# Pre-LN attention and FP4 FFN on eight cores: another row layout for the score operands, host-side layout of the inputs, and no clearing

## The chip, the cores and the metric

One Trainium2 chip; the program runs on 8 of its cores, each with its own inputs, without any exchange between them. The metric is the device time in microseconds of the slowest core. The median of 3 runs of the kernel before is 145.94 us (145.9 to 146.25).

## What is computed

The input `x` is 1 x 2048 x 128 (float32). The reference, cut to what matters here:

```
y = x + attention(layernorm(x)) ; out = y + ffn(layernorm(y))

attention: 16 heads of 8 dimensions, causal
  q, k, v = split_heads(x @ Wq.T), split_heads(x @ Wkv.T)     q *= 8 ** -0.5
  sim = q @ k.T ; sim = where(causal_mask, -max, sim)
  m = max(sim, -1) ; e = exp(sim - m) ; out = (e @ v) / (sum(e) + 1e-8)
  return out @ Wo.T

ffn: h = silu(fp4(x) @ fp4(w_gate).T) * (fp4(x) @ fp4(w_up).T)
  return fp4(h) @ fp4(w_down).T         inner size 352; fp4 in blocks of 16
```

## The kernel before

Core c owns the tokens c, c + 8, c + 16, ... (256 of the 2048) and computes their output rows. Every core normalises and projects all 2048 key tokens for itself, in four chunks of 512 (`x_keys`, chunks 0 to 3), and its own 256 tokens (`x_own`, block "q"). The blocks in order are q, 0, 1, 2, 3.

**Setup of a block.** SP loads its tokens (`load`, L737 and L740). DVE takes the statistics (L983, L986), POOL the reciprocal root (L801, L803), DVE normalises in tiles of 128 (xn, L993). PE transposes (L1158), ACT copies to SBUF (L902), PE projects with `wa`, which holds Wq, Wk, Wv, Wo (L1164 for q and k, L1168 for v). q is written by DVE with its scale (L1002). A q or k value is then held as a sum of three bf16 parts: part 1 by ACT (L877 for q, L887 for k), the rest by DVE or POOL (L652, L647), part 2 by ACT (L881), part 3 by DVE or POOL (L656). `SPLIT_ON_VEC` says that q and chunks 0 and 1 are DVE's, chunks 2 and 3 POOL's.

**Spreads.** A score is computed as one product over stacked rows: six products of a part of q with a part of k (`Q_PARTS`, `K_PARTS`), 16 rows for each (2 heads x 8 dimensions), 96 rows in all, so that QP and KP hold, for each of 8 pairs of heads, row `16 * product + dimension`. The parts lie on 128 partitions as (head, dimension, pair); a DMA per block and product, a spread, moves one part from its 128 partitions to 16 rows of QP or KP (8 KB for each of these rows). There are 30 spreads of 128 KB: 24 on SP's queue (L751) and 6 on POOL's (L830, `POOL_SPREADS`). `wait_part` (L667) makes each wait for its part, and for the memset that cleared its target.

**Clearing.** The products run over all 128 partitions. POOL sets QP to 0 (`qp_zero`, L807) and each chunk of KP to 1.0 (`ones`, L811). Rows 96 to 98 of QP are later filled with the three parts of minus the row maximum, so that with the ones in KP the second product gives `sim - m` at once; the remaining rows count for nothing, since QP is 0 there.

**Attention.** The work is cut into 8 units (2 segments of 128 own tokens x 4 groups of 4 heads). `score` (L1101, mask L1106): 72 banks of 128 x 512, each reduced to its maximum by DVE (L965, L967); `max` and `max_T` bring the maxima into QP's rows, over PE and ACT (L1174, L921) or over PE, ACT and two DMAs (L1177, L925, L760); `prob` (L1122, mask L1126) computes the scores again transposed and ACT takes the exponential (L867); `pv` (L1146) sums the values. Then come the output projection and the FFN with its FP4 quantisation (`quant`, L705 to L723). `warm` steps (L1071) are products of the identity that nobody reads; they fill idle time of PE.

**Order of the work.** `make_orders` (L372) plans the whole program at build time: greedily, by ready time and `rank` (L337), with an assumed duration for each step and engine (`STAGES`, `stages`) and assumed latencies (`DMA_LATENCY` 1.7). It gives each of the five engines a fixed list of steps, and each engine executes its list in order; semaphores hold it where something is not there yet. Steps of the kinds in `IN_ORDER` keep their order by block. Among steps that can start on an engine at once the lowest rank goes first; the ranks of the setup are

```
RANK = {"score": -5.81, "max": -20.66, "ffn": 6.82, "weights": 41.99,
        "setup": (-4.3, -3.3, -4.0, -17.8, 3.3), "proj_v": 5.9, "ones": 42.09, "pv_lag": -0.43}
```

SP's list begins with the loads x_q, chunks 0, 1, 2, wa (L742), chunk 3, and the FFN weights (L744, L745).

Of the kernel before, what the change touches and what calls it, by code (L numbers as in the profile page):

```python
# [54 lines left out]
STACK = 2 * DH  # L55
MAX_ROW = STACK * len(Q_PARTS)

# [27 lines left out]
def block_no(b):  # L85
    return SETUPS.index(b)
# [45 lines left out]
def on_diagonal(s, kt):  # L132
# [18 lines left out]
    "load": (("sp", LOAD_US),), "load_w": (("sp", LOAD_US),), "load_wf": (("sp", 2 * LOAD_US),),  # L151
    "warm": (("pe", 0.165),), "qp_zero": (("pool", 1.85),), "ones": (("pool", 1.85),),
# [16 lines left out]
IN_ORDER = {"load", "ones", "counts", "ln_stats", "ln_rstd", "ln_norm", "proj", "rest_1", "part_2", "part_3", "max"}  # L169
# [59 lines left out]
def needs(step, eng):  # L229
# [6 lines left out]
    if kind == "load_w":  # L236
        return after("load", 0)
# [13 lines left out]
    if kind == "spread":  # L251
# [4 lines left out]
        return part_there + (after("ones", b) if b != "q" else after("qp_zero"))  # L256
# [80 lines left out]
def rank(step):  # L337
# [23 lines left out]
    if kind == "qp_zero":  # L361
        return RANK["setup"][0] + RANK["ones"]
# [4 lines left out]
    if kind == "ones":  # L367
        return RANK["setup"][block_no(a[0])] + RANK["ones"]
# [95 lines left out]
def bass_preln_attention_fp4_ffn(nc, x_keys, x_own, w_attn, w_gate_up, w_down, out):  # L464
# [21 lines left out]
    with ExitStack() as ctx:  # L486
# [239 lines left out]
        key_view = x_keys.rearrange("(c t p) d -> c p t d", t=TILES, p=P)  # L726
        own_view = x_own.rearrange("(t p) d -> p t d", p=P)
# [538 lines left out]
```

## Time and profile before

| | |
|---|---|
| median of 3 runs, slowest core | 145.94 us (145.9 to 146.25) |
| profiled execution, first to last instruction of core 3, the slowest | 144.1 us |
| the same of the other cores | 139.8 to 144.0 us |
| busy share: PE, DVE, ACT, POOL | 90%, 71%, 44%, 35% |
| chain that ended last: PE, DVE, DMA | 73%, 11%, 11% |
| DMA queues: SP's, POOL's | 5.28 MB, 0.79 MB |
| read from HBM | 1.98 MB |

The profiled execution is told by its span alone; the median of the runs is 1.84 us above it, which holds what lies before the first and after the last instruction and the difference between executions. PE's share counts the `warm` products (25.6 of its 130.1 us), and says little about how much of the work is real; the chain of waits and the table by stage say more. "Share" of the DMA engines is the mean over 16 engines, and can pass 1 where packets of two queues overlap.

### The profile page before, as it was taken

What the parts mean: (1) busy time and instruction counts of PE and PEld (TensorE: products, weight loads), DVE (VectorE), ACT (ScalarE), POOL (GpSimd) and SP (SyncE); (2) the same over time, 40 slices, a digit from 0 to 9 for tenths busy, and PEclk for the clock granted to TensorE, in tenths of its full rate; (3) what the DMA queues carried; (4) which work ended last, traced back from release to release, by engine and by line L of the source; (5) the groups of instructions that cost most, each with busy time, mean ns of one, the idle gap of its engine ahead of it and who ended that gap; (6) DMA issues with size and microseconds to landing.
All of it is one profiled execution on the core that took longest, in us unless ns stands there. A gap on an engine that the chain in (4) does not pass through costs nothing.

```text
span 144.1 us, 4205 instructions; the slowest of 8 cores (139.8 to 144.1 us)
## 1 busy us (share of the span) xinstructions
PE 130.1 (90%) x1686; PEld 79.4 (55%) x1686; DVE 102.2 (71%) x287; ACT 64.0 (44%) x156; POOL 50.0 (35%) x108
## 2 busy tenths in 40 slices
PE   4918998509999999999999999999999999999977
PEld 4907876404455445445544344434446555799966
DVE  5884589973568877768877787776999126159981
ACT  3000374600123466444634663454778779540120
POOL 8708762960026741002002002000799064420610
PEclk9995699975799999999999999999999999999999
DMA  3881099999991062400000000000000000000001
GB/s 112 203 192 44 14 163 102 123 115 116 115 102 39 1 113 67 50 0 0 5 0 5 1 0 5 0 1 7 0 5 2 5 0 5 0 5 0 5 0 36
DMA packets 7617, 6.32 MB, mean 44 GB/s; under 512 B 815, under 2 KB 7279, under 8 KB 7599
## 3 DMA queue, kind: packets, MB, share of 16 engines
q1 hardware_dynamic: 7311, 5.28, 24.1%
q0 software_dynamic: 288, 0.79, 4.0%
q8 instruction: 13, 0.21, 0.7%
q14 instruction: 5, 0.04, 0.1%
HBM read 1.98 MB, written 0.13 MB: 15 GB/s over the span
## 4 chain that ended last, share of the span: by engine, by line
PE 73%; DVE 11%; DMA 11%; SPq 3%; issue 1%; ACT 0%
PE ps L1101 18%; PE ps L1146 17%; PE ps L1122 16%; DMA wa<-w_attn 6%; DMA KP<-parts 5%; PE ps L1071 5%; PE ps L1106 5%; PE ps L1164 2%; DVE xn L993 2%; PE ps L1126 1%; PE ps L1158 1%; SPq L751 1%; DVE q_a L712 1%; PE ps L1181 1%; SPq L740 1%
## 5 line engine op out<-in xcount | busy, mean ns | idle before, releaser
L867 ACT ACTIVATE probs<-ps 128x512 f32<-128x512 f32 (+3 forms) x96 | 42.5, 479 | 24.4 <-PE ps L1126 18.7
L965 DVE TENSOR_REDUCE part_max<-ps 128x1 f32<-128x512 f32 x64 | 42.4, 687 | 14.0 <-PE ps L1106 8.4
L1101 PE MATMUL ps<-KP,QP 128*64 128x512 bf16 (+1 forms) x160 | 31.5, 393 | 5.7 <-DMA KP<-parts 5.7
L1146 PE MATMUL ps<-probs,V 128*9 128x128 f32 (+7 forms) x768 | 31.1, 243 | 0.0
L1122 PE MATMUL ps<-QP,KP 128*128 128x256 bf16 (+3 forms) x192 | 30.0, 246 | 0.0
L1071 PE MATMUL ps<-ident_b 128*128 128x128 bf16 x328 | 25.6, 243 | 2.1 <-POOL ident_b L786 2.1
L1071 PEld LDWEIGHTS ps<-ident_b 128*128 128x128 bf16 x328 | 23.6, 111 | 3.9 <-POOL ident_b L786 2.0
L841 POOL CAST neg_parts<-neg_max 128x4 bf16<-128x4 f32 x8 | 1.5, 186 | 56.4 <-DVE neg_max L973 56.4
L1122 PEld LDWEIGHTS ps<-QP,KP 128*128 128x128 bf16 x192 | 12.1, 97 | 13.7 <-issue 8.3
L1146 PEld LDWEIGHTS ps<-probs,V 128*9 128x9 f32 x768 | 12.0, 88 | 11.9 <-issue 6.4
L1101 PEld LDWEIGHTS ps<-KP,QP 128*64 128x64 bf16 x160 | 8.8, 107 | 17.5 <-issue 9.9
L902 ACT COPY xn_T<-ps 128x512 f32<-128x512 f32 (+1 forms) x5 | 2.7, 544 | 23.5 <-PE ps L1158 23.5
L1126 PE MATMUL ps<-prob_mask,ident_b 128*128 128x64 bf16 x64 | 12.2, 192 | 0.0
L993 DVE TENSOR_SCALAR xn<-x_sb,mean_var,rstd 128x128 f32<-128x128 f32 x16 | 9.9, 1009 | 0.1
L1106 PE MATMUL ps<-strip_mask,strip_rows 128*128 128x256 bf16 x32 | 9.2, 287 | 0.0
L1164 PE MATMUL ps<-xn_T,wa 128*128 128x512 f32 (+1 forms) x10 | 5.7, 657 | 3.7 <-DMA wa<-w_attn 3.7
L719 POOL TENSOR_TENSOR q_a<-q_a,q_m 88x256 f32<-88x256 f32 (+2 forms) x10 | 6.0, 607 | 7.0 <-DVE q_m L717 7.0
L967 DVE TENSOR_REDUCE part_max<-ps 128x2 f32<-128x512 f32 x8 | 5.5, 693 | 3.9 <-PE ps L1106 3.9
L811 POOL MEMSET KP<- 128x2048 uint32 x4 | 7.2, 1808 | 0.0
L1014 DVE TENSOR_SCALAR den<-ps 128x4 f32<-128x4 f32 x8 | 1.3, 158 | 7.7 <-PE ps L1181 7.6
L1106 PEld LDWEIGHTS ps<-strip_mask,strip_rows 128*128 128x128 bf16 x32 | 3.1, 96 | 6.0 <-issue 4.1
L1126 PEld LDWEIGHTS ps<-prob_mask,ident_b 128*128 128x128 bf16 x64 | 6.2, 98 | 0.1
(112 smaller groups left out, 151.0 us busy)
## 6 DMA issues: line engine op xcount, KB each, us to landing
KP<-parts SPq DMA_DIRECT2D x19, 128.0 KB, 7.5
x_sb<-x_keys SPq DMA_DIRECT2D x4, 256.0 KB, 5.9
QP<-parts SPq DMA_DIRECT2D x5, 128.0 KB, 6.0
KP<-parts POOLq DMA_DIRECT2D x5, 128.0 KB, 7.1
wgu_in<-w_gate_up SPq DMA_DIRECT2D x1, 352.0 KB
wa<-w_attn SPq DMA_DIRECT2D x1, 256.5 KB, 8.4
QP<-neg_row SPq DMA_DIRECT2D x12, 1.5 KB
wd_in<-w_down SPq DMA_DIRECT2D x1, 176.0 KB
```

The source lines that it names most:

```text
L719: ins = unit.tensor_tensor(a, a, m, ALU.add)
L811: nc.gpsimd.memset(KP[:, :, c * CHUNK:(c + 1) * CHUNK].bitcast(U32), 0x3F803F80).then_inc(ones_ready, 1)
L867: nc.scalar.activation(probs[:, i % P_RING, 0:n], ps[:, bank_of[step], 0:n], ACT.Exp).then_inc(prob_done, 1)
L965: ins = nc.vector.tensor_reduce(part_max[:, u, r, slot:slot + 1], filled_bank, AX_X, ALU.max)
L993: nc.vector.tensor_scalar(xn[:, n, t], tokens[:, t], mean_var[:, n, t, 0:1], rstd[:, n, t:t + 1], ALU.subtract, ALU.mult).then_inc(xn_done, 1)
L1071: pe.matmul(ps[:, ACC_BANK, P:2 * P], ident_b[:], ident_b[:], start=True, stop=True, skip_group_check=True)
L1101: mm = pe.matmul(ps[k * P // 2:(k + 1) * P // 2, slot, col:col + w], QP[:, 2 * g + k, sub:sub + 2].rearrange("p j h i -> p (j h i)"), KP[: ...
L1106: mm = pe.matmul(ps[:, slot, col - STRIP:col], strip_rows[:].rearrange("p k f h i -> p (k f h i)"), strip_mask[:], start=False, stop=True, ...
L1122: mm = pe.matmul(tile[:, k * w:(k + 1) * w], KP[:, 2 * g + k, kt * P:(kt + 1) * P], QP[:, 2 * g + k, subs.start:subs.stop].rearrange("p j ...
L1126: mm = pe.matmul(tile.rearrange("p (k w) -> p k w", k=2)[:, :, 0:2 * SUB], ident_b[:], prob_mask[:].rearrange("p (k w) -> p k w", k=2), st ...
L1146: mm = pe.matmul(ps[32 * h:32 * h + DH + 1, ACC_BANK, P - n:P].rearrange("p (j i) -> p j i", i=SUB), V1[:, kt, g * QUAD + h, :], tile[:, : ...
L1164: mm = pe.matmul(bank[:, 0:w], wq if a[0] == "q" else wk, xn_T[:, n, 0:w], start=True, stop=True)
```

## The change

- QP and KP get row `6 * dimension + product` instead of `16 * product + dimension`. A spread writes its 16 rows six apart, each from the same source partitions as before. The order of the 96 rows changes; the sum over them does not.
- The score products run over rows 0 to 95 only, the prob products over rows 0 to 98. QP is no longer set to 0 and KP no longer to 1.0: the step `qp_zero` and POOL's four `ones` steps are gone, and with them the waits of the spreads and of PE for them.
- Ones are still needed in rows 96 to 98 of KP. DVE sets them for one pair of heads, among its first instructions; a new step `ones` on SP waits for that and issues one DMA that copies them to the other seven pairs (3 partitions x 7 x 4 KB). PE waits for it ahead of the first prob. In the planner it has the rank of block q, no prerequisite, and SP's time of a DMA.
- `wa` is loaded by a DMA issued on ScalarE (step `load_w`, no prerequisite) instead of on SP.
- `x_keys`, `x_own` and `w_gate_up` are laid out on the host by partition: x_keys is (4, 128, 4, 128), so that one partition's four tokens of a chunk are 2 KB in a row in HBM; before, they were four pieces of 512 B.

The planner runs again on the changed steps, so every engine's list can change.

```diff
-STACK = 2 * DH
-MAX_ROW = STACK * len(Q_PARTS)
+PRODUCTS = len(Q_PARTS)
+MAX_ROW = 2 * DH * PRODUCTS
+SUM_ROWS = MAX_ROW + 3
...
-    "load": (("sp", LOAD_US),), "load_w": (("sp", LOAD_US),), "load_wf": (("sp", 2 * LOAD_US),),
-    "warm": (("pe", 0.165),), "qp_zero": (("pool", 1.85),), "ones": (("pool", 1.85),),
+    "load": (("sp", LOAD_US),), "load_w": (("act", 0.1),), "load_wf": (("sp", 2 * LOAD_US),),
+    "warm": (("pe", 0.165),), "ones": (("sp", DMA_US),),
...
-IN_ORDER = {"load", "ones", "counts", "ln_stats", ...
+IN_ORDER = {"load", "counts", "ln_stats", ...
...
-    if kind == "load_w":
-        return after("load", 0)
...
-        return part_there + (after("ones", b) if b != "q" else after("qp_zero"))
+        return part_there
...
-            return after("max_T", u, extra=0.0 if u in DIRECT_UNITS else DMA_LATENCY)
+            return after("max_T", u, extra=0.0 if u in DIRECT_UNITS else DMA_LATENCY) + after("ones", extra=DMA_LATENCY)
...
-    if kind == "qp_zero":
-        return RANK["setup"][0] + RANK["ones"]
+    if kind == "ones":
+        return RANK["setup"][0]
...
         def wait_part(eng, b, part):
-            if b == "q":
-                eng.wait_ge(qp_cleared, 1)
-            else:
-                eng.wait_ge(ones_ready, b + 1)
...
-                    sp.dma_start(x_q[:], own_view).then_inc(xq_loaded, 16)
+                    sp.dma_start(x_q[:], x_own).then_inc(xq_loaded, 16)
...
-                    sp.dma_start(x_sb[:, c], key_view[c]).then_inc(x_loaded[c], 16)
-                elif kind == "load_w":
-                    sp.dma_start(wa[:], w_attn).then_inc(w_loaded, 16)
+                    sp.dma_start(x_sb[:, c], x_keys[c]).then_inc(x_loaded[c], 16)
+                elif kind == "ones":
+                    sp.wait_ge(ones_ready, 1)
+                    sp.dma_start(KP[MAX_ROW:SUM_ROWS, 1:PAIRS],
+                                 KP[MAX_ROW:SUM_ROWS, 0:1].broadcast_to([SUM_ROWS - MAX_ROW, PAIRS - 1, N])).then_inc(ones_spread, 16)
...
-                    sp.dma_start(dst[STACK * r:STACK * (r + 1)], parts[:, block_no(b), which[r]]).then_inc(qk_spread[b], 16)
+                    sp.dma_start(dst[r:MAX_ROW:PRODUCTS], parts[:, block_no(b), which[r]]).then_inc(qk_spread[b], 16)
...
-                elif kind == "qp_zero":
-                    nc.gpsimd.memset(QP[:].rearrange("p a j h i -> p (a j h i)").bitcast(U32), 0).then_inc(qp_cleared, 1)
-                elif kind == "ones":
-                    c = a[0]
-                    nc.gpsimd.memset(KP[:, :, c * CHUNK:(c + 1) * CHUNK].bitcast(U32),
-                                     0x3F803F80).then_inc(ones_ready, 1)
...
         def _(act):
...
+                if kind == "load_w":
+                    nc.scalar.dma_start(wa[:], w_attn).then_inc(w_loaded, 16)
...
             nc.vector.memset(part_max[:], MASKED).then_inc(maxima_cleared, 1)
+            nc.vector.memset(KP[MAX_ROW:SUM_ROWS, 0].bitcast(U32), 0x3F803F80).then_inc(ones_ready, 1)
...
-                                           QP[:, 2 * g + k, sub:sub + 2].rearrange("p j h i -> p (j h i)"),
-                                           KP[:, 2 * g + k, k0:k0 + w], start=(col == 0), stop=True, skip_group_check=True)
+                                           QP[0:MAX_ROW, 2 * g + k, sub:sub + 2].rearrange("p j h i -> p (j h i)"),
+                                           KP[0:MAX_ROW, 2 * g + k, k0:k0 + w], start=(col == 0), stop=True, skip_group_check=True)
...
+                        if u == 0:
+                            pe.wait_ge(ones_spread, 16)
...
-                        mm = pe.matmul(tile[:, k * w:(k + 1) * w], KP[:, 2 * g + k, kt * P:(kt + 1) * P],
+                        mm = pe.matmul(tile[:, k * w:(k + 1) * w], KP[0:SUM_ROWS, 2 * g + k, kt * P:(kt + 1) * P],
...
-            "x_keys": np.concatenate([np.repeat(x[0:1], copies, axis=0), x[:N - copies]]),
-            "x_own": np.ascontiguousarray(x[core::CORES]),
+            "x_keys": by_partition(np.concatenate([np.repeat(x[0:1], copies, axis=0), x[:N - copies]]).reshape(CHUNKS, TILES, P, D)),
+            "x_own": by_partition(x[core::CORES].reshape(SEGS, P, D)),
```

## Rows read from the trace of the kernel before

**Rows 1.** The page: its first line, and the DMA engines in 40 slices.

```profile
span 144.1 us, 4205 instructions; the slowest of 8 cores (139.8 to 144.1 us)
DMA  3881099999991062400000000000000000000001
```

**Rows 2.** Busy time by stage: from:to, length, then busy us and instructions of each engine.

```profile
42.00:126.00 84.00, 84.00 (x1244) 41.61 (x1244) 59.62 (x140) 48.43 (x124) 24.96 (x62) 1.00 0.08 14
```

**Rows 3.** The same stages, PE and PEld, instructions of L1071 alone.

```profile
32.30:42.00 9.70, 1.81 (x15) 1.31 (x15) 0.73 1.10 117
42.00:126.00 84.00, 1.29 (x12) 0.82 (x12) 1.00 0.08 14
```

**Rows 4.** Timeline of PE on core 7, from 28 us.

```profile
core 7 of [0, 1, 2, 3, 4, 5, 6, 7], span 139.8 us
28.95 0.64 PE L1101 MATMUL ps<-KP,QP 128*64 128x512 bf16 x2 [5.31 <-DMA KP<-parts]
```

**Rows 5.** Timeline of core 3: start, us, instruction, [idle before it <- releaser].

```profile
32.74 0.64 PE L1101 MATMUL ps<-KP,QP 128*64 128x512 bf16 x2 [5.70 <-DMA KP<-parts]
...
39.38 0.11 PEld L1101 LDWEIGHTS ps<-KP,QP 128*64 128x64 bf16 x2 [0.76 <-DMA KP<-parts]
```

**Rows 6.** The chain of waits in order of time: start, us, what.

```profile
2.82 8.37 DMA wa<-w_attn
...
24.77 7.51 DMA KP<-parts
```

**Rows 7.** Timeline of DVE, 4 to 24 us (xn of chunks 0, 1, 2 in turn).

```profile
4.61 0.84 DVE L983 BATCH_NORM_STATS2 stats<-x_sb 128x6 f32<-128x128 f32 x4
...
8.01 1.08 DVE L993 TENSOR_SCALAR xn<-x_sb,mean_var,rstd 128x128 f32<-128x128 f32 x4
...
12.56 0.69 DVE L1002 TENSOR_TENSOR qk_rest<-ps,head_scale 128x512 f32<-128x512 f32 x1 [2.14 <-PE ps L1164]
13.35 2.38 DVE L993 TENSOR_SCALAR xn<-x_sb,mean_var,rstd 128x128 f32<-128x128 f32 x4
16.47 0.69 DVE L652 TENSOR_TENSOR qk_rest<-qk_rest,parts 128x512 f32<-128x512 f32 x1 [0.73 <-ACT parts L877]
18.61 0.69 DVE L647 TENSOR_TENSOR qk_rest<-ps,parts 128x512 f32<-128x512 f32 x1 [1.45 <-ACT parts L887]
19.22 2.97 DVE L993 TENSOR_SCALAR xn<-x_sb,mean_var,rstd 128x128 f32<-128x128 f32 x4
22.11 1.27 DVE L656 TENSOR_TENSOR parts<-qk_rest,parts 128x512 bf16<-128x512 f32 x2
```

**Rows 8.** Busy time by stage as in rows 2; last: clock, DMA share, GB/s.

```profile
2.00:8.00 6.00, 5.60 (x54) 5.25 (x54) 5.48 (x24) 0.38 (x2) 4.79 (x8) 1.00 0.81 211
17.80:19.00 1.20, 1.20 (x12) 1.20 (x11) 0.39 (x1) 1.01 (x2) 0.05 (x1) 1.00 0.73 188
24.80:32.30 7.50, 2.24 (x36) 2.05 (x34) 6.65 (x13) 2.90 (x6) 6.26 (x7) 0.89 1.12 119
32.70:37.50 4.80, 4.76 (x23) 2.29 (x24) 1.98 (x3) 0.51 (x1) 0.00 (x0) 0.50 1.11 116
```

**Rows 9.** Issues by line (ns) and time to landing: L751, then L740.

```profile
L751 SPq DMA_DIRECT2D KP<-parts x19: 547/547/622, 18.6 to 56.6; - x19
...
DMA to landing us min/median/max: 3.4/6.8/11.5
...
L740 SPq DMA_DIRECT2D x_sb<-x_keys x4: 432/478/505, 1.2 to 3.4; - x4
...
DMA to landing us min/median/max: 3.2/5.9/8.6
```

**Rows 10.** The page, costliest groups: POOL's memsets of KP.

```profile
L811 POOL MEMSET KP<- 128x2048 uint32 x4 | 7.2, 1808 | 0.0
```

**Rows 11.** Timeline of SP's queue: the loads of chunks 0 to 2.

```profile
1.23 1.54 SPq L740 DMA_DIRECT2D x_sb<-x_keys  x3
```

**Rows 12.** Weight loads, groups by line: of 88 rows and of 128.

```profile
L1216 PEld LDWEIGHTS ps<-wd_T,hq_T 88*128 88x128 f32 x16 | 2.0, 191 | 0.2 <-ACT hq_T L935 0.2
...
L1188 PEld LDWEIGHTS ps<-wa,attn_T 128*128 128x128 f32 x4 | 0.6, 190 | 0.0
```

More of the change, by code:

```diff
@@ L167 @@
 NO_BANK = {"pv", "warm", "down"}
-IN_ORDER = {"load", "ones", "counts", "ln_stats", "ln_rstd", "ln_norm", "proj", "rest_1", "part_2", "part_3", "max"}
+IN_ORDER = {"load", "counts", "ln_stats", "ln_rstd", "ln_norm", "proj", "rest_1", "part_2", "part_3", "max"}
 BANK_SHARE = {"score": 2, "prob": 5}
@@ L313, in all_steps @@
              for b in SETUPS]
-    steps += [(kind, c) for kind in ("ones", "counts", "proj_v") for c in range(CHUNKS)]
+    steps += [(kind, c) for kind in ("counts", "proj_v") for c in range(CHUNKS)]
     steps += [("warm", *w) for w in WARM_STEPS]
-    steps += [("qp_zero",), ("load_w",), ("load_wf",), ("part_1", "q"), ("w_T", 0), ("w_T", 1), ("wd_T",)]
+    steps += [("ones",), ("load_w",), ("load_wf",), ("part_1", "q"), ("w_T", 0), ("w_T", 1), ("wd_T",)]
     steps += [("spread", b, r) for part in range(3) for b in SETUPS for r, p in spreads(b) if p == part]
@@ L366, in rank @@
         return RANK["setup"][block_no(a[0])] + RANK["proj_v"]
-    if kind == "ones":
-        return RANK["setup"][block_no(a[0])] + RANK["ones"]
     return RANK["setup"][block_no(a[0])]
@@ L559, in bass_preln_attention_fp4_ffn @@
         consts_ready, idents_ready = sem("consts_ready"), sem("idents_ready")
-        qp_cleared, maxima_cleared, acc_cleared = sem("qp_cleared"), sem("maxima_cleared"), sem("acc_cleared")
+        maxima_cleared, acc_cleared = sem("maxima_cleared"), sem("acc_cleared")
         scale_set, strip_rows_set = sem("scale_set"), sem("strip_rows_set")
-        ones_ready = sem("ones_ready")
+        ones_ready, ones_spread = sem("ones_ready"), sem("ones_spread")
         v_counted = sem("v_counted")
@@ L677, in wait_part @@
                 eng.wait_ge(part3_done[split_by(b)], split_count(b))
-            if b != "q" and part == 0:
-                eng.wait_ge(ones_ready, b + 1)
         def spread_to(b):
@@ L859, in _ @@
                 kind, *a = step
-                if kind == "prob":
+                if kind == "load_w":
+                    nc.scalar.dma_start(wa[:], w_attn).then_inc(w_loaded, 16)
+                elif kind == "prob":
                     u, kt = a
@@ L1094, in _ @@
                             wait_spread(pe, c)
-                            pe.wait_ge(ones_ready, c + 1)
                     slot = take(step)
@@ L1121, in _ @@
                     for k in range(2):
-                        mm = pe.matmul(tile[:, k * w:(k + 1) * w], KP[:, 2 * g + k, kt * P:(kt + 1) * P],
-                                       QP[:, 2 * g + k, subs.start:subs.stop].rearrange("p j h i -> p (j h i)"),
+                        mm = pe.matmul(tile[:, k * w:(k + 1) * w], KP[0:SUM_ROWS, 2 * g + k, kt * P:(kt + 1) * P],
+                                       QP[0:SUM_ROWS, 2 * g + k, subs.start:subs.stop].rearrange("p j h i -> p (j h i)"),
                                        start=(k == 0), stop=True, skip_group_check=True)
@@ L1244, in pairs_last, with by_partition @@
         return np.ascontiguousarray(np.asarray(w).reshape(PAIRS, 2, DH, D).transpose(3, 1, 2, 0).reshape(D, D))
+    def by_partition(tiles):
+        return np.ascontiguousarray(np.swapaxes(tiles, -3, -2))
     x = np.asarray(L0_attn_x).reshape(N, D)
```

10 lines of the change are left out of this document (3 added, 7 removed).

## The prediction

> **What bounds the kernel now.** I read the page first, for the shape: 144.1 us of span, and DMA engines nearly full until about 42 us and idle afterwards [rows 1]. So the kernel has a setup in which data is moved, and a long stretch in which it computes.
>
> Next the stages. From 42 to 126 us PE is busy for 84.00 of 84.00 us, and only 1.29 us of it is idle-time filler (L1071); DVE has 59.62 us there [rows 2, 3]. What starts that stretch sooner ends it sooner. The last 18.1 us (FFN) hold no attention work and are not touched.
>
> Eight cores run the same program, and that lets me check that a shift passes through. On core 7 the first score product runs at 28.95 us, on core 3 at 32.74; their spans are 139.8 and 144.1 us [rows 1, 4, 5]. 3.8 us at the front became 4.3 us at the end. I take one for one.
>
> What sets 32.74 us? The chain of waits starts with the load of wa (2.82 to 11.2 us) and has, just before the first product, 7.51 us for a DMA from `parts` to KP [rows 6]. Between them lies DVE's setup work, up to part 3 of chunk 0 at about 22.8 us [rows 7]. Chunk 1 arrives later still: PE waits for it at 39.38 us [rows 5]. Between 32.7 and 37.5 us the granted clock is 0.50, that is 1.2 GHz, after PE had stood idle 5.70 us [rows 5, 8].
>
> Is that 7.51 us latency or queueing? SP's spreads of 128 KB took from 3.4 us, with a median of 6.8 us [rows 9]. While spreads run the DMA engines are full and move 119 GB/s; the loads from HBM ran at 211 GB/s with engines less full [rows 8]. Queueing, then, of transfers that go slowly: 131,072 bytes at 119 GB/s are 1.10 us each.
>
> **The change, part by part.**
>
> *Spreads with rows six apart (30 transfers).* Before, one spread writes 16 neighbouring partitions; after, 16 partitions spread over 0 to 95, with the same bytes, sources and row lengths. No row shows such a write. Low end for its rate: the 119 GB/s of now, 1.10 us each (a rate still lower is rival D). High end: the 211 GB/s of the loads, which write all 128 partitions, 0.62 us each [rows 8]. From 17.8 to 19.0 us, when the first Q spreads (rows 0 to 15, 64 to 79 and, on POOL's queue, 16 to 31) were in flight together, 188 GB/s were moved at a share of 0.73 [rows 8]: more partitions at once, more bytes. I therefore take the high end. SP needs 0.547 us to issue one [rows 9], plus waits, so at 0.62 us each the queue hardly grows and each lands in the 3.4 us of the shortest. The Trainium skill, "SBUF — State Buffer" (Door 1: The DMA port swizzle), says that partitions 0 to 15 reach only four of 16 ports and gives 104 GB/s for them; our 119 GB/s agree. By its table rows 0, 6, ..., 90 reach 13 ports, none of which serves more than two of the 16 rows. By that rule the high end is right; the rows alone leave the low end possible (rival B).
>
> *Nothing cleared.* POOL loses five memsets, four of them 1.81 us each on KP [rows 10]. They cost DVE more than POOL: four xn instructions take 1.08 us with POOL idle, 2.38 and 2.97 us with a memset beside them [rows 7]. That is 1.30 + 1.89 = 3.2 us on DVE ahead of chunk 0's part 3. Spreads from POOL no longer wait for a memset either.
>
> *Ones.* DVE gets a memset of 1024 words in three partitions. POOL's of 2048 words take 1.81 us [rows 10], so about 0.9; it follows DVE's first memsets and ends near 2.4 us. The planner's rank puts `ones` on SP right behind the load of x_q and ahead of chunk 0, so SP waits for DVE there, and everything behind it is late (four loads of x, the FFN weights, all spreads): chunk 0 is issued at about 2.9 us instead of 1.23 [rows 11]. Then its own transfer, 84 KB. How many engines serve three partitions no row shows. All 16 at 211 GB/s: 0.4 us. Three of them, at 211/16 = 13.2 GB/s each: 2.2 us, in which chunk 0's share on these three waits. I take 0.9. The shortest load of a chunk took 3.2 us to landing [rows 9], so chunk 0 lands at 2.9 + 3.2 + 0.9 = 7.0 us; DVE began on it at 4.61 [rows 7]. This part costs 2.4 us. The Trainium skill, "DMA: Bandwidth & Descriptors" (Why a DMA increments its semaphore by 16 and not by 1), ties the number of engines to the outermost size, here three. By that rule the term is 2.2 instead of 0.9 us and the time 1.3 us longer. PE waits for the ones only at the first prob, long after.
>
> *wa on ScalarE's queue.* It is issued in ACT's first two microseconds instead of at 2.82, behind x_q and not behind three chunks. All loads share the engines; x_q, wa, chunk 0 and the ones are some 0.74 MB, 3.5 us at 211 GB/s, so it is there by 6 to 7 us, not 11.2. It has slack, as DVE's own order reaches the product with wa (L1002) only at about 12 us (below). If it came at 11.2 as now, that would cost under 1 us. Its one issue on ACT, some 0.5 us, falls where nothing waits for ACT. At nothing.
>
> *Inputs by partition.* Rows of x become 2 KB long instead of 512 B. The short ones already ran at 211 GB/s; later chunks come 0 to 1 us sooner, hidden behind DVE. At nothing.
>
> *Products over 96 and 99 rows instead of 128.* A weight load of 88 rows takes 191 ns, one of 128 rows 190 [rows 12]. Nothing.
>
> **The sum.** Up to chunk 0's part 3 DVE does, in order, stats 0, xn q, stats 1, xn 0, stats 2, L1002, xn 1, rest q, rest 0, xn 2, part 3 twice. From 4.61 to 22.8 us that is 18.2 us, of which 2.14 + 0.73 + 1.45 = 4.3 us are waits for the product with wa and for ACT [rows 7]. Those descend from the late wa and the slow clock behind it; without them and the 3.2 us of inflated xn 10.7 us of work are left. Begun at 7.0 us it ends at 17.7; I leave 0.3 us of gaps: 18.0. The last spread's issue ends 1.9 us later, as now; landing 3.4; PE's start 0.4. First score at 23.7 us instead of 32.74: **9.0 us**. Behind it, chunk 1 came 6.6 us after the first score. Of the 4.8 us at 0.50 about 3.4 were real products (the rest is filler), which lose half, 1.7 us, and in all 1.8 us of that stage were filler [rows 3, 8]. With chunk 1 some 3 us behind chunk 0 I give back half of these 3.5 us: **1.8 us**. Together 10.8: 144.1 - 10.8 = 133.3 us of span. The median of the runs, 145.94, stands 1.84 us over the profiled span (what lies around it, and other executions); that stays. **Forecast: 135.1 us.** Its own range: chunk 0 from 6 to 9 us, DVE gaps from 0 to 3, none or all of the 3.5 us: 131.5 to 138.
>
> **Rivals.** *A second bound in the setup (C).* The planner orders all five engines anew, and it believes its own transfer times. If DVE's order puts chunks 2 and 3 or the weight quantisation ahead of what the first units need, or PE's fillers land badly, half of the gain goes, 5 to 6 us: **140 us**. For it: DVE waits only 4.3 of 18.2 us already now [rows 7]. Against: of its work 3.2 us go. *Spreads no faster (B).* The rate stays 119 GB/s, because reading 128 partitions into 16 is slow in itself. Then the queue stays full from the first spread on, which goes out when part 1 of Q is there: 13.4 us, L1002's 12 plus its 0.69 and ACT's copy, instead of about 16.5 [rows 7]. 3.1 us sooner: **142.8 us**. *Slower (D).* Writing partitions six apart costs at the engines' write side instead of gaining. Twelve spreads of r us must land before the first score: 13.4 + 12 r + 2 = 32.3 gives r = 1.41 us, 93 GB/s. From there down the kernel is slower. At half of today's rate, r = 2.2: 41.8 us, 9.5 us late, **155.4 us**. Nothing in the rows speaks for it but that none shows such a write. *The change doesn't do what it says (E).* wa and x land as late as now, DVE keeps its waits and SP's wait for the ones is added, while spreads do run faster: 7.5 - 3.4 = 4.1 us less, 2.4 us more: **144.2 us**.
>
> **How the numbers follow.** Forecast 0.66, C 0.14, B 0.11, E 0.04, D 0.05. No more than 2 in 10 may be left out: 131.5 to 141 holds the forecast's own range and C, and leaves out B, D and E. A measurement here tells 0.3% (0.44 us) from no change. Faster: all but D and a sliver, 0.93; same 0.02; slower 0.05.
>
> **What would show it.** Spreads at 3 to 4 us to landing and over 180 GB/s; first score at 22 to 25 us; groups of four xn at 1.1 us throughout; stats of chunk 0 near 7 us, behind a wait for its DMA; chunk 1 within 4 us of the first score; few real products at 1.2 GHz; and from there to the FFN a stretch as long as before. I am wrong if spreads still land in 7 us (B, D), if they land fast and the first score comes past 27 us (C), or if the front moves and the end does not.

## The result, and the profile after

The changed kernel takes 181.89 us (median of 4 executions, 181.19 to 182.47) against 146.02 us for the kernel before on the same chip. The ratio is 1.245, with a 95% interval of 1.240 to 1.250: slower by a quarter, where the forecast said 135.1 us and faster. Some executions of a program on eight cores are slower with the cores of one die at a lower granted clock; ratios here leave them out, and the two runs with one short product are given without a ratio.

The page of the changed kernel, its span and the slices that answer to [rows 1], with the clock:

```profile
span 180.6 us, 4167 instructions; the slowest of 8 cores (178.0 to 180.6 us)
PE 165.5 (92%) x1686; PEld 85.2 (47%) x1686; DVE 99.0 (55%) x288; ACT 64.7 (36%) x156; POOL 41.7 (23%) x103
...
PEclk9957999655555555555555555555556999999999
DMA  3592579710000000000000000000000000000000
```

Every slice is 4.5 us. The DMA engines are done by about 41 us, where before they were nearly full until about 42 us. PE is busier than before. But the row PEclk reads 5 from 36 to 135 us. Over its whole span every core has a mean granted clock of 0.69 to 0.71; in the kernel before they had 0.95 to 0.98.

The same by stage, core 3 (stretch, its length, busy time and instructions of PE, PE's weight loads, DVE, ACT, POOL; then the granted clock, DMA share, GB/s). It answers to [rows 2]:

```profile
0.00:35.20 35.20, 23.29 (x220) 20.29 (x221) 25.82 (x91) 12.51 (x23) 21.21 (x42) 0.87 0.61 161
35.20:45.00 9.80, 9.80 (x45) 3.62 (x47) 5.46 (x9) 0.00 (x0) 0.62 (x2) 0.50 0.14 38
45.00:137.00 92.00, 91.69 (x753) 33.12 (x750) 48.26 (x95) 29.41 (x75) 8.54 (x36) 0.50 0.01 1
137.00:160.00 23.00, 23.00 (x424) 11.97 (x417) 6.48 (x31) 17.65 (x43) 7.52 (x17) 0.96 0.01 3
...
```

From the first score product at 35.20 us until 137 us TensorE runs at 0.50, its lower level of 1.2 GHz, and is busy for practically all of that time: 9.80 of 9.80 and 91.69 of 92.00 us. It gets 2.4 GHz back only when hardly any score products are left. The Trainium skill, "TensorE: Matmul & The Clock Gate" (What's actually happening), says that the throttled state is the default and that activity releases it. This trace does not bear that out for a PE that is merely busy: it was busy for 101.49 of 101.80 us and stayed at 0.50.

Which products became longer? The costliest groups of PE, first of the changed kernel, then of the kernel before (count, then busy us and mean ns of one):

```profile
L1082 PE MATMUL ps<-KP,QP 96*64 96x512 bf16 (+1 forms) x160 | 46.5, 592 | 4.9 <-DMA KP<-parts 4.9
L1104 PE MATMUL ps<-QP,KP 99*128 99x256 bf16 (+3 forms) x192 | 39.3, 306 | 0.3 <-issue 0.3
L1128 PE MATMUL ps<-probs,V 128*9 128x128 f32 (+7 forms) x768 | 38.2, 293 | 0.0
L1108 PE MATMUL ps<-prob_mask,ident_b 128*128 128x64 bf16 x64 | 15.0, 234 | 0.0
L1087 PE MATMUL ps<-strip_mask,strip_rows 128*128 128x256 bf16 x32 | 12.6, 394 | 0.0
```

```profile
L1101 PE MATMUL ps<-KP,QP 128*64 128x512 bf16 (+1 forms) x160 | 31.5, 393 | 5.7 <-DMA KP<-parts 5.7
L1146 PE MATMUL ps<-probs,V 128*9 128x128 f32 (+7 forms) x768 | 31.1, 243 | 0.0
L1122 PE MATMUL ps<-QP,KP 128*128 128x256 bf16 (+3 forms) x192 | 30.0, 246 | 0.0
L1126 PE MATMUL ps<-prob_mask,ident_b 128*128 128x64 bf16 x64 | 12.2, 192 | 0.0
L1106 PE MATMUL ps<-strip_mask,strip_rows 128*128 128x256 bf16 x32 | 9.2, 287 | 0.0
```

All of them, those whose rows did not change too: 15.0 us for scores, 9.3 for prob, 7.1 for the product with V, 2.8 and 3.4 for the masks, 37.6 us together (PE's whole busy time grew a little less, from 130.1 to 165.5 us). The profiled spans differ by 180.6 - 144.1 = 36.5 us, of which 35.20 - 32.74 = 2.5 us are lost ahead of the first score [rows 5] and (180.6 - 35.20) - (144.1 - 32.74) = 34.0 us behind it.

The front did not do what was forecast either. The timeline of the changed kernel, core 3 (start, length, engine, line, operation; in brackets the idle time before and what ended it), for [rows 5, 7]:

```profile
2.68 0.91 SPq L731 DMA_DIRECT2D KP<-KP  x1
3.63 4.39 SPq L728 DMA_DIRECT2D x_sb<-x_keys  x4
9.54 0.87 DVE L966 BATCH_NORM_STATS2 stats<-x_sb 128x6 f32<-128x128 f32 x4 [4.56 <-DMA x_sb<-x_keys]
12.42 1.08 DVE L976 TENSOR_SCALAR xn<-x_sb,mean_var,rstd 128x128 f32<-128x128 f32 x4
15.19 2.13 DVE L976 TENSOR_SCALAR xn<-x_sb,mean_var,rstd 128x128 f32<-128x128 f32 x8
23.25 12.46 SPq L741 DMA_DIRECT2D KP<-parts  x18
35.20 0.64 PE L1082 MATMUL ps<-KP,QP 96*64 96x512 bf16 x2 [4.95 <-DMA KP<-parts]
```

DVE gets chunk 0 at 9.54 us, and PE starts scores at 35.20 us after an idle 4.95 us. Yet spreads are fast. The issue table, for [rows 9] (KB each, median us from issue to landing):

```profile
KP<-parts SPq DMA_DIRECT2D x19, 128.0 KB, 3.0
...
QP<-parts SPq DMA_DIRECT2D x5, 128.0 KB, 2.4
...
wa<-w_attn ACTq DMA_DIRECT2D x1, 256.5 KB, 3.6
```

In their stretch the core moves 221 GB/s, where it moved 119 before [rows 8]. The transfers did what the forecast said. What is different is the order in which the planner now wants them. The lists of SP and PE before and after, cut to the setup and without PE's fillers (step, block, product; or unit, bank; x_T is the transpose of a chunk, proj and proj_v its projections):

```
SP before: ... spread q..., (0,1) (0,3) (0,4)  (1,0) (1,2) (1,5) (1,3) (1,4)  (2,0) (2,5) (2,3) (2,4)  (3,...)
SP after:  ... spread q..., (2,0) (2,5) (1,0) (2,3) (1,2) (1,5) (2,4) (1,3) (1,4)  (0,1) (0,3) (0,4)  (3,...)
PE before: ... proj_v 2, score (0,0) (0,1) (0,2), x_T 3, score (1,0) (1,1), proj 3, score (0,3) (0,4) (1,2), proj_v 3, ...
PE after:  ... x_T 3, proj 3, proj_v 3, score (4,8) (4,9) (4,10) (0,3) (0,4) (1,3) (1,4) (2,3) (0,0) ...
```

Before, the kernel begins with chunk 0 and transposes and projects chunk 3 among its first scores. After, it begins with a bank of unit 4 that needs chunk 2, and has transposed and projected everything ahead of its first score. DVE's list changed too: chunk 3's normalisation now comes ahead of part 3 of chunk 0. So three things changed together: short rows, a later and different start, and no setup products behind it. The experiments take them apart.

### The profile page after: what moved, and what is told of

Same layout as the page of the kernel before. It is cut to its first block, busy times and chain, and to the rows that moved or that the text cites. A ratio compares the mean times of both kernels' runs of the same rounds, so it can differ in the third digit from the quotient of the medians.

```text
span 180.6 us, 4167 instructions; the slowest of 8 cores (178.0 to 180.6 us)
## 1 busy us (share of the span) xinstructions
PE 165.5 (92%) x1686; PEld 85.2 (47%) x1686; DVE 99.0 (55%) x288; ACT 64.7 (36%) x156; POOL 41.7 (23%) x103
## 3 DMA queue, kind: packets, MB, share of 16 engines
HBM read 1.98 MB, written 0.13 MB: 12 GB/s over the span
## 4 chain that ended last, share of the span: by engine, by line
PE 80%; DVE 7%; DMA 6%; SPq 3%; ACT 2%; issue 1%
PE ps L1082 23%; PE ps L1104 18%; PE ps L1128 18%; PE ps L1087 6%; PE ps L1054 4%; DMA x_sb<-x_keys 3%; SPq L741 3%; DMA KP<-parts 2%; PE ps L1146 2%; PE ps L1108 2%; PE ps L1140 1%; PE ps L1163 1%; PE ps L1183 1%; ACT parts L865 1%; PE ps L1198 1%
## 5 line engine op out<-in xcount | busy, mean ns | idle before, releaser
L948 DVE TENSOR_REDUCE part_max<-ps 128x1 f32<-128x512 f32 x64 | 43.3, 689 | 34.9 <-PE ps L1082 22.8
L1082 PE MATMUL ps<-KP,QP 96*64 96x512 bf16 (+1 forms) x160 | 46.5, 592 | 4.9 <-DMA KP<-parts 4.9
L1104 PE MATMUL ps<-QP,KP 99*128 99x256 bf16 (+3 forms) x192 | 39.3, 306 | 0.3 <-issue 0.3
L1128 PE MATMUL ps<-probs,V 128*9 128x128 f32 (+7 forms) x768 | 38.2, 293 | 0.0
L1104 PEld LDWEIGHTS ps<-QP,KP 99*128 99x128 bf16 x192 | 13.4, 107 | 24.2 <-issue 16.8
L1082 PEld LDWEIGHTS ps<-KP,QP 96*64 96x64 bf16 x160 | 10.2, 129 | 24.3 <-issue 18.6
L1108 PE MATMUL ps<-prob_mask,ident_b 128*128 128x64 bf16 x64 | 15.0, 234 | 0.0
L1087 PE MATMUL ps<-strip_mask,strip_rows 128*128 128x256 bf16 x32 | 12.6, 394 | 0.0
L1108 PEld LDWEIGHTS ps<-prob_mask,ident_b 128*128 128x128 bf16 x64 | 8.2, 128 | 0.7
L1140 PE MATMUL ps<-ident,xn 128*128 128x128 f32 x18 | 3.4, 315 | 4.9 <-DVE xn L976 4.9
L966 DVE BATCH_NORM_STATS2 stats<-x_sb 128x6 f32<-128x128 f32 x16 | 3.5, 278 | 4.6 <-DMA x_sb<-x_keys 4.6
```

Source lines behind the costliest of these rows:

```text
L948: ins = nc.vector.tensor_reduce(part_max[:, u, r, slot:slot + 1], filled_bank, AX_X, ALU.max)
L1082: mm = pe.matmul(ps[k * P // 2:(k + 1) * P // 2, slot, col:col + w], QP[0:MAX_ROW, 2 * g + k, sub:sub + 2].rearrange("p j h i -> p (j h i) ...
L1087: mm = pe.matmul(ps[:, slot, col - STRIP:col], strip_rows[:].rearrange("p k f h i -> p (k f h i)"), strip_mask[:], start=False, stop=True, ...
L1104: mm = pe.matmul(tile[:, k * w:(k + 1) * w], KP[0:SUM_ROWS, 2 * g + k, kt * P:(kt + 1) * P], QP[0:SUM_ROWS, 2 * g + k, subs.start:subs.sto ...
L1108: mm = pe.matmul(tile.rearrange("p (k w) -> p k w", k=2)[:, :, 0:2 * SUB], ident_b[:], prob_mask[:].rearrange("p (k w) -> p k w", k=2), st ...
L1128: mm = pe.matmul(ps[32 * h:32 * h + DH + 1, ACC_BANK, P - n:P].rearrange("p (j i) -> p j i", i=SUB), V1[:, kt, g * QUAD + h, :], tile[:, : ...
```

## The experiments

Each ran beside the kernel before on the same chip; ratios are to it, with 95% intervals. "Old plan" means that the planner's input, and so every engine's list, stays that of the kernel before. Where single cores are compared it is within one execution of one kernel, unless the text says otherwise. All kernels compute the whole reference; fillers are products of the identity with itself that nobody reads.

### Are short rows slow by themselves?

The kernel before, with the rows of both products cut and nothing else:

```diff
-  QP[:, 2 * g + k, sub:sub + 2] ... KP[:, 2 * g + k, k0:k0 + w]
+  QP[0:96, 2 * g + k, sub:sub + 2] ... KP[0:96, 2 * g + k, k0:k0 + w]
-  KP[:, 2 * g + k, kt * P:(kt + 1) * P] ... QP[:, 2 * g + k, subs...]
+  KP[0:99, 2 * g + k, kt * P:(kt + 1) * P] ... QP[0:99, 2 * g + k, subs...]
```

> The kernel before, with one edit: the score products take rows 0 to 95 and the prob products rows 0 to 98 instead of all 128; clearing, spreads, loads and every engine's order stay. Theory R (products over fewer than 128 rows are what leaves TensorE at 1.2 GHz in the changed kernel): granted clock 0.50 through most of the attention as in the changed kernel, and a time of 172 to 186 us. Theory P (the new plan, which begins with a bank of unit 4 and waits long for it, is what keeps the clock low): the plan is the old one here, so 146 us within 1 us and a clock of 1.00 from 38 us on.

147.55 us, ratio 1.0096 (1.0056 to 1.0135). Short rows alone are not the cause. The clock is lost ahead of the first score here too, on every core, and it comes back on every core. Its windows on core 3 (columns as above):

```profile
36.00:38.00 2.00, 2.00 (x8) 0.85 (x7) 1.34 (x3) 0.00 (x0) 0.00 (x0) 0.50 1.06 107
38.00:40.00 2.00, 2.00 (x8) 0.43 (x6) 0.21 (x1) 1.07 (x2) 0.00 (x0) 0.58 1.12 127
...
42.00:126.00 84.00, 84.00 (x1243) 41.64 (x1243) 59.49 (x140) 48.55 (x124) 24.77 (x61) 1.00 0.07 13
```

On core 3 the full clock returns at about 39.7 us instead of 37.5 [rows 8]. From the first score to the return it takes 4.4 to 9.5 us over the eight cores, where the kernel before takes 3.6 to 5.0; that this is the whole of the 1.4 us is not shown. And from 42 to 126 us the short products hold 1.00 and fill the stretch as before.

What ran ahead of the return? On core 3 it was chunk 3's projections (L1164), 128 rows:

```profile
36.84 2.02 PE L1164 MATMUL ps<-xn_T,wa 128*128 128x512 f32 x2
```

Other cores say something else. Core 2, timeline and windows:

```profile
33.74 1.14 PE L1071 MATMUL ps<-ident_b 128*128 128x128 bf16 x9
...
35.38 1.12 PE L1158 MATMUL ps<-ident,xn 128*128 128x128 f32 x4
```

```profile
34.00:36.00 2.00, 2.00 (x14) 1.37 (x12) 1.08 (x2) 0.00 (x0) 0.00 (x0) 0.50 1.06 105
36.00:38.00 2.00, 2.00 (x14) 0.84 (x13) 0.76 (x2) 0.58 (x1) 0.00 (x0) 0.66 1.20 129
```

There the clock is back at 37.4 us, and the projections begin at 38.05. On five of the eight cores it returns 0.5 to 1.1 us before the projections begin, on one while they run, on two after them; in the kernel before it returns 0.7 to 1.6 us before them on all eight. With short rows what stands ahead of the return on all eight cores is other 128-row work: nine fillers and chunk 3's four transposes (L1158). The new plan still has the nine fillers among its first scores (at 37.09 us on core 3), but neither the transposes nor the projections.

### Which rows, in the new plan?

The changed kernel with all 128 rows in both products. The ones go to rows 96 to 127 (896 KB, behind the loads), DVE clears QP there:

```diff
-  KP[MAX_ROW:SUM_ROWS, 1:PAIRS] <- ... (ahead of load 0)
+  KP[MAX_ROW:P, 1:PAIRS] <- ... (behind load_wf)
-  QP[0:MAX_ROW, ...], KP[0:MAX_ROW, ...] / KP[0:SUM_ROWS, ...], QP[0:SUM_ROWS, ...]
+  QP[:, ...], KP[:, ...]                 / KP[:, ...], QP[:, ...]
```

> The changed kernel with the products over all 128 rows again (DVE sets rows 96 to 127 of QP to 0 and of KP to 1.0 for one pair, and one DMA behind the loads copies the ones to the other pairs); orders as in the changed kernel. The short products alone, in the old plan, cost next to nothing (b_rows_both: 1.0096), so theory R as first put has fallen. Theory R2: once the clock is at 1.2 GHz (PE idle before the first score product), short products do not bring it back, while full ones, or the projections of the last chunk that the old plan has among the first scores, do. Then here the clock is 1.00 some 6 us after the first score product: 145 to 151 us. Theory P: only the projections and other full work among the scores would have brought it back, the row count of the scores doesn't matter: clock 0.50 for some 100 us, 176 to 183 us.

145.91 us, ratio 0.995 (0.991 to 0.999): 36 us are back, in the new plan, with a first score at 31.9 to 33.6 us. The clock row of its page:

```profile
PEclk9999999955555999999999999999999999999999
```

The clock is lost ahead of the first score as in the changed kernel, but it returns 3 to 13 us behind the first score, and from 50 us on it is 1.00 on every core. Cores 0 and 2 lose it a second time at 45 to 46 us and have it back by 50.

To see how much of this is the place of the ones, the changed kernel with only their DMA moved behind the loads:

```diff
-  ("ones",) : sp.wait_ge(ones_ready, 1); sp.dma_start(KP[96:99, 1:PAIRS], ...)     (ahead of load 0)
+  the same behind load_wf
```

> The changed kernel with the DMA of the ones (three partitions) behind the loads on SP's queue instead of ahead of chunk 0. The ones' DMA is what made the loads late (chunk 0 at 9.5 us): chunk 0's stats begin at 5 to 6.5 us and the first score product comes 2 to 4 us sooner, at 31 to 33 us; the time falls by as much if the clock stays as it is, 177.5 to 180 us. If the loads are slow by their new layout instead: stats at 8 us or later, 181 to 182 us.

178.07 us, ratio 1.220 (1.214 to 1.226). Its timeline, core 1, the slowest:

```profile
6.93 0.87 DVE L967 BATCH_NORM_STATS2 stats<-x_sb 128x6 f32<-128x128 f32 x4 [1.17 <-DMA x_sb<-x_keys]
...
31.87 0.64 PE L1083 MATMUL ps<-KP,QP 96*64 96x512 bf16 x2 [4.78 <-DMA KP<-parts]
```

Against the slowest core of the changed kernel chunk 0 comes 2.6 us earlier, the first score 3.3, and the whole time is 3.8 us shorter. Over all cores DVE begins on chunk 0 at 5.0 to 6.9 us instead of 9.0 to 9.5, and the first score comes at 28.6 to 31.9 us instead of 33.7 to 35.3. The 84 KB in three partitions are a real cost, but a tenth of the loss. Against this kernel, 178.07 to 145.91, the rows are worth 32.2 us. One of its 32 core executions (4 of 8 cores) ended at 140.1 us with a mean clock of 0.988; it was not profiled.

Then one product at a time, both from the kernel with 128 rows. Score over 96 rows and prob over 128:

```diff
-  QP[:, 2 * g + k, sub:sub + 2] ... KP[:, 2 * g + k, k0:k0 + w]
+  QP[0:MAX_ROW, 2 * g + k, sub:sub + 2] ... KP[0:MAX_ROW, 2 * g + k, k0:k0 + w]
```

> As a_full_rows_2 (changed kernel's plan, all 128 rows, 145.9 us), but the score products over rows 0 to 95 again; the prob products keep 128. If the score products' rows decide whether the clock comes back: 0.50 until about 137 us as in the changed kernel, 174 to 181 us. If the prob products' rows decide: 144 to 148 us. If both count in part: the clock comes back late, when prob products make up more of the mix, 150 to 172 us.

And score over 128, prob over 99:

```diff
-  KP[:, 2 * g + k, kt * P:(kt + 1) * P] ... QP[:, 2 * g + k, subs...]
+  KP[0:SUM_ROWS, 2 * g + k, kt * P:(kt + 1) * P] ... QP[0:SUM_ROWS, 2 * g + k, subs...]
```

> As a_full_rows_2, but the prob products over rows 0 to 98; the score products keep 128. If the score products' rows decide: clock back within some 6 to 12 us, 144 to 149 us. If the prob products' rows decide: 0.50 for most of the attention, 170 to 181 us.

179.44 us with short scores (3 executions, 179.01 to 179.59), 145.68 us with short prob (one execution; kernel before: 145.94). The clock rows of their pages, short scores first:

```profile
PEclk9969997555555555555555555555557999999999
```

```profile
PEclk9999999985557999999999999999999999999999
```

The score products decide it: the same plan, the same spreads, the same loss ahead of the first score; 128-row scores bring the clock back and 96-row scores do not. But not always. In the first kernel single cores got it back early, here core 3 at about 53.5 us, with prob and mask products of 128 rows between the scores:

```profile
50.00:55.00 5.00, 5.00 (x44) 2.31 (x42) 2.94 (x5) 2.01 (x5) 0.77 (x4) 0.64 0.02 4
55.00:60.00 5.00, 5.00 (x74) 2.42 (x74) 3.72 (x7) 2.06 (x8) 0.77 (x4) 1.00 0.00 1
```

That core ended at 146.5 us, the slowest beside it at 177.2. Over 3 executions of 8 cores 8 of 24 ended at 141.5 to 153.8 us with mean clocks of 0.87 to 0.98 (two of the three executions are known by these numbers alone); in the changed kernel, where prob is short too, none of 32 did. The metric is the slowest core, so it helps nothing.

### Can other products bring it back?

The changed kernel with 80 fillers of 128 rows ahead of its first score product, where PE is idle anyway:

```diff
                     if i == 0:
+                        idle(80)
                         wait_spread(pe, "q")
```

> The changed kernel as it is, with 80 more filler products (128x128x128, about 61 ns each at 2.4 GHz) ahead of the wait for the first score product, where PE stood idle from 30.3 to 35.2 us. Theory R2 (the clock is lost in that idle stretch, and only getting it back fails): clock 1.00 at the first product and after, so 147 to 152 us. If short products can't even hold the clock in this plan: it falls to 0.50 soon after the fillers, 175 to 183 us.

177.01 us, ratio 1.212 (1.207 to 1.217), and yet it says much. The fillers bridge the gap, and every core shows 1.00 from 30 to 44 us. Then core 1 and core 5 part:

```profile
40.00:44.00 4.00, 3.12 (x22) 1.09 (x20) 3.97 (x8) 0.00 (x0) 0.67 (x4) 1.00 0.00 0
44.00:50.00 6.00, 5.21 (x50) 2.62 (x54) 5.52 (x11) 3.34 (x10) 1.64 (x9) 1.00 0.00 1
...
60.00:130.00 70.00, 69.88 (x1104) 37.76 (x1103) 42.47 (x120) 41.26 (x100) 13.92 (x38) 1.00 0.01 3
```

```profile
40.00:44.00 4.00, 2.87 (x23) 1.13 (x21) 3.96 (x8) 0.00 (x0) 0.78 (x4) 1.00 0.00 0
44.00:50.00 6.00, 5.46 (x39) 2.38 (x36) 4.79 (x10) 2.96 (x9) 1.54 (x8) 0.70 0.00 1
...
60.00:130.00 70.00, 70.00 (x606) 25.25 (x604) 34.49 (x68) 24.06 (x59) 4.75 (x19) 0.50 0.01 1
```

From 40 to 44 us DVE is busy for 3.97 of 4.00 us reducing banks and PE waits for it: a second gap, which the new plan makes by having all scores and no prob here. Core 1 came through it and ran 1104 products between 60 and 130 us; core 5 lost the clock and ran 606. Their spans are 142.9 and 174.5 us. Over 5 executions 5 of 40 cores came through, at 142.4 to 143.0 us. So the changed kernel with the full clock has a span of 143 us, hardly less than the 144.1 us of before: its order and the place of the ones take back what the faster setup gains.

The same fillers ahead of the fifth score bank, when the clock is already lost:

```diff
                     slot = take(step)
+                    if i == 4: idle(80)
```

> The changed kernel as it is, with 80 filler products of 128 rows ahead of the fifth score bank, some 3 us after the first, where the clock is at 1.2 GHz; they take about 8 us there. If 128-row work in the place that chunk 3's projections have in the old plan is what brings the clock back (theory R2): 1.00 at the end of the fillers, and a time of 152 to 158 us (8 us later than with full rows, 145.9) on cores that do not lose it again; where DVE's stretch near 40 to 50 us lets PE stand idle again, a core loses it a second time and ends at 175 us or more, as five cores of a_fillers did. If the order of the scores and not the filled rows holds the clock down: all cores at 0.50 on, 186 to 190 us.

183.97 us, ratio 1.260 (1.256 to 1.264). Core 1, windows:

```profile
36.00:40.00 4.00, 4.00 (x32) 2.75 (x29) 2.25 (x4) 0.00 (x0) 0.00 (x0) 0.50 0.27 76
40.00:44.00 4.00, 4.00 (x72) 3.90 (x70) 0.00 (x0) 0.00 (x0) 0.00 (x0) 1.00 0.00 0
...
50.00:60.00 10.00, 8.61 (x60) 3.70 (x60) 7.02 (x13) 3.59 (x11) 2.10 (x11) 0.68 0.00 0
60.00:130.00 70.00, 70.00 (x599) 24.68 (x597) 35.22 (x64) 22.35 (x57) 3.08 (x16) 0.50 0.01 2
```

128-row products did bring the clock back, on all cores (0.97 to 1.00 from 40 to 44 us). It went again in the gap that followed, 1.39 us of idle PE between 50 and 60 us, and then nothing brought it back before 130 us. Once is not enough in this plan, on most cores: of 32, two ended at 149.6 and 149.7 us with a mean clock of 0.966.

### The parts of the change in the old plan

Only the spreads, rows six apart:

```diff
-  sp.dma_start(dst[STACK * r:STACK * (r + 1)], ...)
+  sp.dma_start(dst[r:MAX_ROW:6], ...)
```

> The kernel before with one edit: each spread writes its 16 rows six apart instead of next to each other. If the write side held them back (as forecast): landing about 3 us instead of 6.8, over 180 GB/s, first score product at 28 to 29 us instead of 32.7, time 140 to 143 us. If the changed kernel's fast spreads come from something else (no loads or memsets beside them): landing near 6 us and 146 us within 1 us.

142.32 us, ratio 0.975 (0.963 to 0.987): faster, by some 3.5 us. Spreads land in 2.4 us (KP) and 3.1 us (QP) instead of 6.8 [rows 9]:

```profile
KP<-parts SPq DMA_DIRECT2D x19, 128.0 KB, 2.4
```

The first score comes at 23.8 to 27.1 us instead of 29.0 to 32.7, sooner than expected, and less of it reaches the end: the slowest core gains 5.7 us at the front (27.05 against 32.74) and 3.5 at the end (140.6 against 144.1), as it loses the clock a little later, from about 30 to 37 us.

Only the loads: inputs by partition, and `wa` on ScalarE's queue:

```diff
-  sp.dma_start(x_sb[:, c], key_view[c]) ; sp.dma_start(wa[:], w_attn)
+  sp.dma_start(x_sb[:, c], x_keys[c])   ; nc.scalar.dma_start(wa[:], w_attn)
```

> The kernel before with its plan, inputs by partition and wa issued on ScalarE; spreads and clearing as before. If the late wa was worth something by itself: wa by 5 us, the product with it at 7 to 8 us instead of 11.3, and since the spreads then start sooner but stay slow, 142.5 to 145 us. If all is hidden behind the full DMA engines: 145.5 to 146.5 us.

145.09 us, ratio 0.991 (0.988 to 0.995). The product with `wa` begins sooner (at 7.56 us on core 3, where it began at 11.33 us on core 3 of the kernel before), and the spreads' queue takes most of it back: they land in 8.3 us. The two parts by themselves give 3.5 and 0.9 us; the runs below, with both and without KP's memsets, give more than their sum.

All of it in the old plan but with 128 rows (QP still cleared by POOL, ones in rows 96 to 127 by one DMA behind the loads):

```diff
+  both edits above
+  sp.dma_start(KP[96:128, 1:PAIRS], KP[96:128, 0:1].broadcast_to(...))      (behind load_wf)
-  nc.gpsimd.memset(KP[...chunk...], ones)
```

> The kernel before with its plan and, of the change, all but the short products and the new plan: rows six apart, inputs by partition, wa issued on ScalarE, KP's ones by one DVE memset (rows 96 to 127, one pair) and one DMA behind the loads; QP's memset on POOL stays. Rows six apart alone gave 142.3 us. If the forecast's sum holds with the old order: first score product at 22 to 25 us, 133 to 138 us. If the setup is bound by something else: first product past 25.5 us, 138 to 141 us. If an idle stretch ahead of the first product takes the clock for long: over 141 us.

139.85 us, ratio 0.958 (0.950 to 0.965); first score at 24.9 to 26.2 us. The 896 KB take 14.2 us to land, among the spreads, which take 5.2 us.

And all of it with short rows, as the change has them, nothing cleared, the small ones DMA behind the loads:

```diff
+  as above, but KP[96:99, ...] for the ones, no memset of QP,
+  QP[0:96, ...], KP[0:96, ...] / KP[0:99, ...], QP[0:99, ...]
```

> The kernel before with its plan, and the whole change but for the new plan: rows six apart, inputs by partition, wa on ScalarE, products over 96 and 99 rows, nothing cleared, the ones in three partitions by one DMA behind the loads. Against b_all_full_rows_2 (139.85 us, first score product 26.2 us) the DMA of 896 KB for the ones and QP's memset are gone. If only the plan kept the clock down: first product at 22 to 24 us and 136 to 140 us, as chunk 3's projections among the scores bring the clock back. If the short products keep it down here as well, because the scores now come before anything else: over 165 us on the slowest core.

**136.66 us, ratio 0.935 (0.932 to 0.939).** This beats both kernels. It differs from the kernel with the ones moved (178.07 us) in the plan alone. Core 0 and core 4, timeline:

```profile
22.25 0.41 PE L1092 MATMUL ps<-KP,QP 96*64 96x512 bf16 x2 [2.14 <-DMA KP<-parts]
```

```profile
22.34 0.41 PE L1092 MATMUL ps<-KP,QP 96*64 96x512 bf16 x2 [1.95 <-DMA KP<-parts]
...
28.34 1.66 PE L1156 MATMUL ps<-xn_T,wa 128*128 128x512 f32 x2
```

Core 4, windows:

```profile
24.00:28.00 4.00, 4.00 (x21) 1.94 (x19) 1.79 (x3) 0.59 (x1) 0.00 (x0) 0.50 0.75 149
28.00:30.00 2.00, 2.00 (x9) 0.82 (x7) 0.89 (x2) 0.00 (x0) 0.00 (x0) 0.63 0.03 8
30.00:40.00 10.00, 10.00 (x79) 5.25 (x83) 7.49 (x14) 3.60 (x10) 3.48 (x12) 1.00 0.05 14
```

Six cores keep 1.00 all through and end at 131.2 to 132.3 us. Core 4 lost it at 22.7 us, got it back while chunk 3's projections ran, and ended at 134.8. Its idle time ahead of the first score (1.95 us) was no longer than that of core 0 (2.14 us), which kept the clock. Core 2 lost it too, had it back at 26.2 us, 1.0 us before its projections began, and ended at 133.0.

Last, the same with 40 fillers in that gap:

```diff
                     if i == 0:
+                        idle(40)
                         wait_spread(pe, "q")
```

> b_all_short (136.7 us, the fastest so far; slowest core 134.8 us at a clock of 0.975, the others 131.2 to 133.0) with 40 more fillers ahead of the first score product, where PE stood idle for about 2 us and core 4 then fell to 1.2 GHz from 23 to 29 us. If that idle stretch is what makes one core fall: all cores at 1.000, spans 131 to 133.3 us and 134.5 to 136 us. If the mix of short scores behind it is: one or two cores still fall, 136 to 137.5 us.

136.91 us, ratio 0.941 (0.936 to 0.946), no gain over the version without. In the profiled execution all eight cores now show 1.000, but they end at 132.5 to 134.7 us, with a first score at 22.2 to 24.5 us and no idle time ahead of it: the fillers push back the undisturbed cores by what they save the others. The loss ahead of the first score is gone, as expected; the time expected with it, 134.5 to 136 us, was missed.

## Why the prediction was wrong

**The step that failed** is "Products over 96 and 99 rows instead of 128 ... Nothing". It compared how long a weight load of 88 rows and one of 128 take [rows 12], and that comparison is right. It did not ask what the rows do to the clock. The forecast had seen that the clock is lost ahead of the first score and returns after 4.8 us [rows 8], and priced that at 1.8 us of gain, as if the return were certain. With 96-row scores in the new plan it is not: the stretch behind the first score grew by 34.0 us, and 32.2 us of time come back with 128 rows (178.07 to 145.91).

**The ones.** Right that SP waits for them and that chunk 0 is late. The term was 2.4 us, to 7.0; the trace has 9.54, so 4.9 us. The issue began at 3.6 us, not 2.9, and the load then took 5.9 us, not 4.1. With three engines' worth for the transfer, the other end of the step's bounds, the time would have been 8.3 us: nearer, and still short. Moved behind the loads it gives 3.8 us of the whole time back.

**Spreads.** Right: 3.0 us to landing and 221 GB/s, where the step said 3.4 and the 211 GB/s of the loads. The rate of rival B is excluded. Alone the edit is worth some 3.5 us (145.8 to 142.3).

**POOL's memsets on DVE.** Right ahead of the first spreads: four xn in 1.08 us, eight in 2.13. Not throughout, as the forecast wanted: the last four, at 22.95 us, took 1.98.

**wa.** Right: landed 3.6 us after its issue on ACT at 0.73 us; DVE reached its product without waiting.

**The first score at 23.7 us.** Wrong for the changed kernel, 35.20 us. The sum took DVE's order and the first bank as they were. Of the 11.5 us between, 9.5 are the order, as the slowest core shows with the same edits and the ones behind the loads: 31.87 us in the new plan, 22.34 in the old one (in the mean of the eight cores 8.3). The ones ahead of the loads cost 3.3 (35.20 against 31.87) where the sum had 2.4, and 1.0 is missing in the old plan too. The order is rival C: its mechanism happened, and its 5 to 6 us were too small, since it did not count that the planner might begin with chunk 2 and send chunk 0 last.

With the old plan the sum nearly holds. That run has the ones behind the loads, so the sum for it is 2.4 us less: first score at 21.3 us, span 130.9, time 132.7. Measured were 21.7 to 22.9 us for the first score, 131.2 to 132.3 for the cores that kept the clock, and 136.66 us of time. Of the 4 us that are missing, 1.0 are at the front of the slowest core (22.34 us) and 2.9 behind its first score (112.5 us instead of 109.6), where it ran at 1.2 GHz for 6.8 us.

**"I take one for one."** It holds at a constant clock (22.25 us gives 131.7 on core 0: 109.4 us behind the first score, where the sum implied 109.6). It took for given that what lies behind the first score is the same work at the same speed. The planner had moved chunk 3's transposes and projections out of it.

**The rivals.** D had the sign and a mechanism that the runs exclude, writes six apart being the fastest here. None had the clock in it, so no range built from them could reach 182 us.

So the cause, as far as it is shown: TensorE loses 2.4 GHz in a gap (ahead of the first score, or where DVE holds it up at 40 to 60 us); 96-row scores then leave it at 1.2 GHz; and the new plan has moved chunk 3's transposes and projections, which stand among the first scores in the old one, ahead of the first score; the 128-row products that it still has among the scores (fillers, masks, V) did not do it. That the rows of the score decide is shown by changing them alone; that 128-row work restores the clock, by adding it alone; that the old plan avoids the loss, by the same edits in it. What of the old order brings it back there is open: the projections cannot be needed for it, as the clock returned before them on five of eight cores with short rows; the four transposes are the other setup work that the new plan moved, and no run tests them alone. Why some cores come through a gap that others don't is open too. And the clock is not the whole loss: at the full clock the changed kernel's span is 143 us, 11 more than the 132 of the old plan, by its later start (34.9 us on core 1, where the old plan with the ones behind the loads has 22 to 23).

## What to carry to other kernels

A row of durations says what an instruction costs at the clock it was given, not what it does to that clock: when a change makes products smaller or moves them away from a gap, find where the trace loses 2.4 GHz, and name the work that brings it back. Where a planner reorders everything after a local edit, run the edit once with the old order: here that alone separates 136.7 from 178.1 us. And a tiny transfer that must wait for an engine does not belong ahead of the loads on their queue.

## What the runs showed that was not expected

- PE busy for 91.69 of 92.00 us at a granted clock of 0.50: a mixed stream of 96-row scores, 99-row prob products and 128-row mask and V products did not restore it in any of 32 core executions. With prob at 128 rows 8 of 24 ended at 154 us or less; with the scores at 128 rows it came back on all 16 cores of the two profiled executions.
- The same short products, once at 1.00, held it for 84 us (42 to 126 us).
- 16 rows written six apart instead of side by side took spreads of 128 KB from 6.8 to 2.4 us (the median to landing of KP's on SP).
- 84 KB into three partitions ahead of the loads delayed the next load by 2.6 us (slowest core of each kernel); 896 KB into 32 partitions took 14.2 us to land.
